# Four moves in a four-layer graph network: earlier register loads, GAT scores from folded weights, one-hot placing of the last expert, norms inside their sections

**Trace summary.** The page is one execution under the profiler, slowest core; times in us unless marked ns, Lnnn a source line. Parts: engine busy times, 40 slices in busy tenths (PEclk is TensorE's granted clock), DMA queues, the critical chain, the costliest instruction groups (busy, mean ns, idle before and its releaser), DMA issues. The chain is left out here.

```text
span 2029.4 us, 26209 instructions
## 1 busy us (share of the span) xinstructions
PE 1691.4 (83%) x8924; PEld 1036.5 (51%) x8925; DVE 794.5 (39%) x2027; ACT 481.3 (24%) x941; POOL 108.7 (5%) x173
## 2 busy tenths in 40 slices
PE   6598989999998899916989996678768999979973
PEld 3245564575474799913666644536213333355542
DVE  6455377611334544414454236422101111241555
ACT  2011224410110122201563115300213322221120
POOL 0011000000000022230000000000000000110000
PEclk9688999999999799957999997796979999979996
DMA  4131135100200577541000201016796399150000
GB/s 142 42 106 46 41 119 210 41 0 1 109 1 28 185 234 246 167 150 51 31 21 0 114 0 73 1 76 259 315 429 262 136 410 429 50 159 0 0 1 25
DMA packets 66780, 238.97 MB, mean 118 GB/s; under 512 B 13597, under 2 KB 17364, under 8 KB 59283
## 3 DMA queue, kind: packets, MB, share of 16 engines
q1 hardware_dynamic: 51565, 210.17, 27.4%
q0 software_dynamic: 15136, 27.77, 4.5%
HBM read 230.44 MB, written 7.43 MB: 117 GB/s over the span
## 5 line engine op out<-in xcount | busy, mean ns | idle before, releaser
L101 PE MATMUL psum<-a_second 128*125 128x512 f32 (+1 forms) x320 | 129.1, 561 | 2.9 <-DVE a_second L2320 2.2
L101 PE MATMUL psum<-a_h,a_u 125*125 125x257 f32 x400 | 95.9, 403 | 36.2 <-DVE a_first L2267 23.4
L98 PE MATMUL psum<-1_ident,1_xn_rows 125*128 125x125 f32 x120 | 23.0, 373 | 107.8 <-PEq L353 79.1
L101 PEld LDWEIGHTS psum<-a_h,a_u 125*125 125x125 f32 x400 | 79.7, 201 | 51.7 <-DVE a_first L2267 24.7
L833 DVE TENSOR_SCALAR a0e_ring<-a0e_node,a0e_key 125x625 f16 x198 | 69.9, 390 | 84.2 <-PE psum L649 77.9
L101 PE MATMUL psum<-a_W,1_xn_turned 128*125 128x512 f32 x200 | 96.6, 635 | 0.0
L101 PEld LDWEIGHTS psum<-a_second 128*125 128x125 f32 x320 | 58.1, 194 | 66.7 <-issue 62.8
L647 PE MATMUL psum<-a0e_ring,a0e_tables 125*128 x198 | 70.5, 413 | 19.9 <-DVE a0e_ring L833 12.3
L2619 PE MATMUL psum<-e_Wa,e_xgT 128*32 128x256 f32 x960 | 80.1, 389 | 3.5 <-DMA e_Wa<-in_L_ffn_W 3.5
L101 PE MATMUL psum<-a_W,a0l_H 128*125 128x512 f32 x190 | 82.3, 594 | 0.7 <-issue 0.7
L2599 PE MATMUL psum<-e_Wa,e_xgT 128*32 128x256 f32 x960 | 62.2, 401 | 22.3 <-DVE e_xgT L2826 15.1
(11 more groups left out here) (611 smaller groups left out, 2964.3 us busy)
## 6 DMA issues: line engine op xcount, KB each, us to landing
e_Wa<-in_L_ffn_W SPq DMA_DIRECT2D x28, 2048.0 KB, 18.6
e_Wb<-in_L_ffn_W SPq DMA_DIRECT2D x28, 2048.0 KB, 20.2
e_W<-in_L_ffn_W SPq DMA_DIRECT2D x16, 2048.0 KB, 12.4
1_xn_turned<-half_shares SPq DMA_DIRECT2D x16, 256.0 KB, 8.2
a_second<-in_L_gnn_W SPq DMA_DIRECT2D x1, 4096.0 KB, 12.6
a_W<-in_L_gnn_W SPq DMA_DIRECT2D x3, 1024.0 KB, 5.1
a_qkv<-half_shares SPq DMA_DIRECT2D x11, 256.0 KB, 3.6
a_W<-in_L_ffn_w_down POOLq DMA_DIRECT2D x1, 2816.0 KB, 16.0
```

Of the source, the lines that this page charges most:

```text
L98: last = nc.tensor.transpose(bank[0:rows, at:at + cols], terms[0], terms[1])
L101: last = nc.tensor.matmul(bank[0:rows, at:at + cols], lhs, rhs, start=(n == 0), stop=(n == len(terms) - 1))
```

**Timings so far.**

| what | us |
|---|---|
| median of 3 runs | 2030.32 (2026.96 to 2034.44) |
| profiled execution | 2031.14 |
| its span | 2029.4 |
| PE busy | 1691.4 |
| DVE busy | 794.5 |
| ACT busy | 481.3 |
| POOL busy | 108.7 |

**Reference program.**

```python
# layer 1: each of 8 experts takes its top 156 nodes
S = softmax(x @ Wg); G, I = top_k(S.T, 156)
new_x = zeros.at[I].add(G * (gelu(x[I] @ W1[e] + b1[e]) @ W2[e] + b2[e]))

# layer 2: two GAT layers of 4 heads x 256, then fc
h = (x @ W).reshape(N, 4, 256)
a_src = sum(h * att_src, -1); a_dst = sum(h * att_dst, -1)
e = leaky_relu(a_src[src] + a_dst[dst], 0.2)
alpha = softmax of e over the edges that end in one node
out = segment_sum(alpha * h[src], dst) + bias      # relu, second GAT, relu, @ fcW + fcb
# beside it a random-feature attention (Wq, Wk, omega, Wv, Wo) on the same normed rows
```

**Change tried.**

1. Layer 0: the 40 register loads are spread out. PE issues five after each of the eight tiles q2 to k4; DVE issues eight after line 789, eight after each line-794 product and eight among the line-800 keys.
2. Layer 1's attention stores the edge weights (`saved_AT`) at the end of SP's list; before, layer 2's first Block did.
3. Layer 1's experts: 96 reductions on DVE (`fold_attention`, 12 units of 8, two units in each of the iterations 1 to 6) multiply both GAT weight matrices with their attention vectors into `ahead.wa`; SP loads W of GAT 1 (2 MB), the vectors, and W of GAT 2 in pieces of 512 KB, from e = 4 on behind a wait for the folds. Masks and self loops are made here (PE, ACT, POOL). The last expert goes without store and gather: PE turns its one-hots (`turn_places`), multiplies them with the rows (`sum`), and DVE adds from PSUM. `turn(6)` goes ahead of `hidden(7)`. The norm follows tile by tile.
4. Layer 2: one Block. Scores come from PE (`scores(L)`, eight columns per tile), the 80 reductions are gone. `sources` of both pairs come early and have a buffer of their own (`wide_src`). Aggregates stand further ahead of each other with projections, queries and attention between; turning of outputs is shared by ACT and DVE; the last sums, turns and `fc` alternate. POOL adds the fc bias. The norm is inside, and the feed-forward keeps its SP and POOL Block and `turn_phase` alone.

The diff, cut to its core:

```diff
-            def load_steps(engine):
-
-                ends = [engine.value_load(step_i[k:k + 1, 1:2], min_val=2 * (k + 1), max_val=EDGE_TILES * (k + 1))
-                        for k in range(WINDOWS)]
+            def load_step(engine, steps, n):
+
+                ends, shifts = steps
+                k = n % WINDOWS
+                if n < WINDOWS:
+                    ends.append(engine.value_load(step_i[k:k + 1, 1:2], min_val=2 * (k + 1), max_val=EDGE_TILES * (k + 1)))
+                else:
+                    shifts.append(engine.value_load(step_i[k:k + 1, 0:1], min_val=-EDGE_TILES * WINDOWS,
+                                                    max_val=EDGE_TILES))
...
+                        if t >= 2:
+
+                            pe.wait_ge(sem["steps_known"], 1)
+                            for n in range(5 * (t - 2), 5 * (t - 1)):
+                                load_step(pe, steps, n)
                     for t in range(TILES):
                         project("k", t)
-                    pe.wait_ge(sem["steps_known"], 1)
-                    ends, shifts = load_steps(pe)
+                        for n in range(5 * (t + 3), 5 * (t + 4)):
+                            load_step(pe, steps, n)
+                    ends, shifts = steps
...
+                sync.dma_start(c.saved_AT, c.AT[:, :, :]).then_inc(sem["weights_saved"], 16)
+                sync.wait_ge(sem["weights_saved"], 16)
...
+                def turn_places():
+
+                    pe.wait_ge(sem["chosen"], EXP1)
+                    for i in range(2):
+                        for_act(("place", i), [turned(TOPC, ROWS, P[:, last_expert % 2, t, i * TOPC:(i + 1) * TOPC],
+                                                      c.ident[0:ROWS, 0:ROWS], at=128 * t) for t in range(4)])
+                    for_act(("place", 2), [turned(TOPC, ROWS, P[:, last_expert % 2, 4, i * TOPC:(i + 1) * TOPC],
+                                                  c.ident[0:ROWS, 0:ROWS], at=128 * i) for i in range(2)])
 
...
+                    if e == last_expert:
+                        turn_places()
                     output(e)
+                    if e == last_expert - 1:
+                        turn(e)
                     if e + 1 < EXP1:
                         hidden(e + 1)
-                    turn(e)
+                    if e != last_expert - 1:
+                        turn(e)
+                kept(("turn", last_expert, 1))
+                for t in range(TILES):
+                    for_dve(("sum", t), [product(ROWS, [(PT[0:TOPC, i, rows_of(t)], rows[:, last_expert % 2, i, :])
+                                                        for i in range(2)], DIM)])
 
...
+                def fold_attention(unit):
+
+                    k, layer2 = unit % CH, unit >= CH
+                    if unit == 0:
+                        dve.wait_ge(sem["gat_landed"], 16)
+                        dve.wait_ge(sem["att1_landed"], 32)
+                    if unit == CH:
+                        dve.wait_ge(sem["att2_landed"], 32)
+                    if layer2:
+                        dve.wait_ge(sem[f"stage_landed{unit % 2}"], 16 * ((unit - CH) // 2 + 1))
+                    weights = stage[:, unit % 2, :] if layer2 else ahead.W1[:, k, :]
+                    start = done.count
+                    for hd in range(GAT_HEADS):
+                        cols = slice(hd * GAT_HID, (hd + 1) * GAT_HID)
+                        for w in range(2):
+                            n = w * GAT_HEADS + hd
+                            nc.vector.tensor_tensor_reduce(
+                                out=junk[:, w, 0:GAT_HID], in0=weights[:, cols], in1=att[:, w, cols], scale=1.0, scalar=0.0,
+                                op0=ALU.mult, op1=ALU.add, accum_out=ahead.wa[:, unit, n:n + 1]).then_inc(done.sem, 1)
+                            if done.up() > start + 1:
+
+                                dve.wait_ge(done.sem, done.count - 1)
+                    dve.wait_ge(done.sem, done.count)
+                    nc.vector.engine_nop().then_inc(sem["att_folded"], 1)
...
-                combine(EXP1 - 1)
-                dve.wait_ge(sem["rows_added"], TILES * EXP1)
+                    if 1 <= e < last_expert:
+                        fold_attention(2 * e - 2)
+                        fold_attention(2 * e - 1)
+                dve.wait_ge(sem["rows_added"], TILES * last_expert)
+                for t in range(TILES):
+                    nc.vector.scalar_tensor_tensor(out=c.x[:, t, :], in0=take(("sum", t))[0:ROWS, :],
+                                                   scalar=gate[:, t, last_expert:EXP1], in1=c.x[:, t, :], op0=ALU.mult,
+                                                   op1=ALU.add).then_inc(sem["vector_freed"], 1)
+                    dve.wait_ge(sem["vector_freed"], for_vector.met)
+                    last = norm.take_stats(t)
+                    if t >= TILES - 2:
+                        norm.on_vector(dve, t - (TILES - 2), last)
+                dve.wait_ge(norm.rows_normed, TILES)
...
+                    if e >= 4:
+
+                        sync.wait_ge(sem["att_folded"], 2 * e - 4)
+                        if e == 4:
+                            for w, name in enumerate(["src", "dst"]):
+                                sync.dma_start(att[:, w, :], bcast(d[f"L2_gnn_att_{name}2"], 128)).then_inc(
+                                    sem["att2_landed"], 16)
+                        for b in range(2):
+                            sync.dma_start(stage[:, b, :], w_view(d["L2_gnn_W2"])[:, 2 * (e - 4) + b, :]).then_inc(
+                                sem[f"stage_landed{b}"], 16)
 
...
+                def scores(L):
+                    xT, chunks = [(c.xnT, CH), (outT, 2 * CH)][L]
+                    for_dve(("a", L), [product(ROWS, [(xT[:, k, rows_of(t)], wa[:, CH * L + k, :]) for k in range(chunks)],
+                                               2 * NH, at=2 * NH * t) for t in range(TILES)])
...
-        norm_phases(core, c, c.x, c.xn, c.xnT)
...
+                for t in range(TILES):
+                    (for_dve if t % 2 else for_act)(("xnT", t), turned_rows(t))
+                kept(("xnT", TILES - 1))
+                used(("xnT", TILES - 2))
+                scores(0)
+                project(0, 0, 0)
+                sources(0, 0)
+                for t in range(1, 4):
                     project(0, 0, t)
+                sources(0, 1)
+                project(0, 0, 4)
+                shifts(0, 0)
                 project(0, 1, 0)
-                sources(0, 0)
+                shifts(0, 1)
                 for t in range(1, TILES):
                     project(0, 1, t)
-                shifts(0, 0)
-                pe.wait_ge(sem["mix_landed"], 32)
...
+                for t in range(TILES):
+                    turn_out(0, t, 0, for_act)
+                    turn_out(0, t, 1, for_dve)
+                pe.wait_ge(sem["w20_landed"], 16)
+                kept(("turn", 0, 0, 0))
+                used(("turn", 0, 0, 1))
+                project(1, 0, 0)
+                kept(("turn", 0, TILES - 1, 0))
+                used(("turn", 0, TILES - 1, 1))
+                scores(1)
+                project(1, 0, 1)
+                sources(1, 0)
+                project(1, 0, 2)
+                project(1, 0, 3)
+                sources(1, 1)
+                shifts(1, 0)
+                project(1, 0, 4)
+                shifts(1, 1)
+                pe.wait_ge(sem["w21_landed"], 16)
                 project(1, 1, 0)
-                sources(1, 0)
...
-                def score(L, j):
-                    start = done.count
-                    for t in range(TILES):
-                        kept(("h", L, j, t))
-                        for hd in (2 * j, 2 * j + 1):
-                            for w in range(2):
...
-                    dve.wait_ge(done.sem, done.count)
-                    nc.vector.tensor_scalar(a_low[:, :, 2 * j:2 * j + 2], a[:, 0, :, 2 * j:2 * j + 2], 0.2, None,
-                                            ALU.mult).then_inc(sem["scored"], 1)
+                def score(L):
+                    bank = take(("a", L))[0:ROWS, 0:2 * NH * TILES].rearrange("p (t w n) -> p w t n", w=2, n=NH)
+                    step(nc.vector.tensor_copy(a[:, :, :, :], bank))
+                    dve.sem_inc(sem["vector_freed"], 1)
...
+                get(Wm["q"], w_view(d["L2_mix_Wq"]), "wq_landed")
+                get(bias[:, :], bcast(d["L2_gnn_b1"]), "bias1_landed")
+
...
-            norm_phases(core, c, c.x, c.xn, c.xnT)
+            turn_phase(core, c, c.xn, c.xnT, CH)
```

More of the change, by code:

```diff
@@ L1588, in _ @@
                                          at=EXP1 * t) for t in range(TILES)])
+                for t in range(2):
+                    masks(t)
                 pe.wait_ge(sem["shares_known"], 1)
@@ L1591, in _ @@
                 spread(1)
+                for t in range(2, TILES):
+                    masks(t)
                 gather(0)
```

660 lines of the change are left out of this document (339 added, 321 removed).

**Predicted.** Work off the other engines pays only where PE waits for it: 153 us of PE idle time. Terms -17.5, -39.5 (experts' loop and tail), -45 and -7.5 sum to -109.5 against 2031.1: 1921.6, taken as 1921; range 1904 to 1946.

**Effect.** Faster: a run takes 5.2% less time than it did.

The changed kernel takes 1924.05 us in the median (1923.62 to 1924.63, 4 runs); beside it the kernel before took 2028.64 (2025.09 to 2034.44, 4 runs). The ratio is 0.948, 95% interval 0.946 to 0.951: faster by 5.2%. The forecast of 1921 was 3 us low. The profiled execution spans 1922.1 us, 107.3 less than the 2029.4 of before. The time was won at four places, and each piece can be set against its term of the sum.

What follows compares the result with a forecast made beforehand.

Steps and rivals of the forecast that it cites:

- the signs that were named: New profile: PE at first window 57 to 61, experts' turns 23.8 apart, layer 2 waits under 5, clock near 1.00.
- Layer 0: Ahead of the first window: register loads spread under queued matmuls at 0.7 us each; -17.5 us, between 0 and -20.
- Loads in line: Rival, 12%: in layer 0 a load waits for PE's queue to empty, 18.4 us stay; kernel at 1939.
- The experts' loop: Layer 1's experts: the fold adds 5.6 us an iteration on DVE against 5.2 of slack; +2 us, from 0 to +10.
- slower: Rival, 2%: the fold sets the experts' pace, at 1.6 us per reduction against 0.35; kernel about 2045.
- The tail: From output(6) to layer 2's first turn: last store, gather, combine and three Blocks gone; -41.5 us.
- The walk: Tail of the experts, timed step by step from output(6) at 841.32 to layer 2's turn at 888.4 instead of 929.91.
- Layer 2: Layer 2's attention, first turn to last fc product: most of 55.5 us of PE waits go; -45 us, between -30 and -55.
- The 13 for the clock behind them: Layer 2's attention: work behind waits runs at a lower granted clock, 2.3 us at each of eight places, some 13 us.
- keeps waiting: Rival, 21%: in layer 2, DVE runs combine behind weigh, scores cost 0.165, 25 us of waits stay; kernel at 1936.
- The boundary: Between layer 2's attention and its feed-forward: 18.59 us of PE idle time become 11.1; -7.5 us.

Runs made afterwards that it cites:

- The DRAM kernel: The changed kernel with the last expert's rows again stored to DRAM and fetched back, without place turns or sums on PE; median 1936.93 us.
- the merged kernel: The changed kernel with layer 2's feed-forward turning its rows in the same Block as SP's first expert loads and POOL's constants; median 1920.8 us.

**Why the prediction was right, step by step.**

**The sum.** Each term came within 2.2 us of what it named, and the errors, -1, +2, 0, +1, -1 and +1 for the end, partly cancel. It is right by its steps and not only in its total, but inside layer 0 and inside layer 2 sizes were off that cancel, and that is luck. Of the signs that were named two did not come: one turn of the experts stands 26.25 behind the one ahead, and the granted clock in layer 2 is 0.96 and not near 1.00. The low end of the range is off as well: its terms make -124.5, so about 1906 and not 1904.

**Layer 0.** Right in mechanism: loads run beside queued matmuls. Their price was put at 0.7, between the two readings 0.63 and 0.76, and is 0.653 at most. The Trainium skill's floor of about 600 ns ("DMA: Bandwidth & Descriptors", section "Latency and other measured facts") agrees with that, and its consequence, loads wholly under a tile, is what came. At 0.7 PE comes at 60, measured is 55.51. Of these 4.5 us 1.0 is an earlier start of the projections (24.50 for 25.54); the other 3.5 are the last tile's five loads, which the forecast had left in the open and which lay under matmuls too. By luck 3.8 are given back: the first window's loop takes 27.6 (59.27 to 86.89) instead of 23.8. Two windows of the changed kernel in that loop:

```profile
59.30:69.30 10.00, 6.91 (x30) 2.70 (x28) 5.84 (x17) 0.60 (x1) 0.00 (x0) 0.79 0.37 149
69.30:79.30 10.00, 8.17 (x28) 2.83 (x27) 4.93 (x14) 0.00 (x0) 0.00 (x0) 0.50 0.00 0
```

The granted clock of TensorE falls from its upper level, 2.4 GHz, to the lower one, 0.50 in the rows, and is there for all of the second row's 10 us; in the first row, at 0.79, it fell some 6 us into the loop. In the kernel before, the first 10 us of the loop from 81.40 on had 0.96. Ahead of the loop PE was now busy without a break from 24.50 on, where before it had idled 18.36; what makes the clock fall earlier no run isolates. The v tile took 3.65, near the 3.46 of the forecast. *Loads in line* is excluded by the changed kernel itself: with loads behind eight of the tiles the 72 records still take 31.16.

**The experts' loop.** The forecast, +2 within 0 to 10, held at +4.2, but the reasoning about slack was incomplete. I compared the fold's 5.6 with 5.2 of slack ahead of one turn and let the gather's idle time absorb the rest. The idle time stands before the fold in program order, so it cannot take the fold up. The chain that counts spans two turns: 31.8 from a turn to the fetched rows, 3.4 for `combine`, 6 for the fold, some 9 to the turn after next, 50 us against two periods of 47.5; the 50.0 is what the trace shows from 768.93 to 818.95. The 31.8 is the one slow fetch; with the 26.6 to 29.4 of the first five experts before, the chain with the fold is 45 to 48, near the two periods at most. So it took the fold and the slow fetch together, and the forecast had let the new loads compete with weight loads only, not with the fetch. Of the 4.2 us 2.5 are the late turn, the rest records behind it at a lower granted clock (0.79 from 819 to 827). Moving the fold removed the slip, doubling it gave 22. The *slower* rival, that the fold sets the pace, has the right mechanism; its point of decision lies far off, since the kernel with twice the work, at 1947.87, is still 79 us below the 2027.06 of the kernel before beside it.

**The tail.** -41.3 for -41.5. The walk holds step by step: the place turns took 1.23 for 1.3, the sums 8.85 for 8.7. The DRAM kernel splits the term into 13 and 28.

**Layer 2.** -43.8 for -45, with two mis-sized pieces that cancel. Waits: 12 kept, 6.7 measured, so 48.8 left and not 43.5. The 13 for the clock behind them no run isolates. Scores: 8.8 taken for the 80 records, 12.47 measured, near the upper bound of 13.2, and 3.1 more on the tile behind. The chain from scores to weighed edges was put at 34 and ends 48.7 after the scores, at 1145.57:

```profile
1142.15 3.42 DVE L2357 TENSOR_TENSOR a_u<-a_u,1_edges_from_to 125x3125 f32<-125x3125 f32 x1 [1.69 <-ACT a_u L2204]
```

Its sources and tops follow PE's own order, and PE's sum starts at 1145.62. The order of work thus has no slack where I had counted 14 us; of these 7 were a miscount, since six of the seven tiles stand behind the scores and one ahead of them. The *keeps waiting* rival did not come, and the kernel with tiles ahead of the scores shows how near it stood: 26 us of waits by order alone. Whether DVE and GpSimd hold each other up, the rule of "SBUF — State Buffer", section "SBUF: two separate sides", in the Trainium skill, no run here settles: POOL's adds ended at 892.5, before the tops began at 893.76. Only in the kernel with the last expert through DRAM do the two meet, for 0.3 us, and there the first top took 0.94 instead of 0.81.

**The boundary.** -8.3 for -7.5. The remaining 10.29 is SP's issues and the norm's end, as the merged kernel shows.

**What to carry to other kernels.**

Put serial register work where the engine has matmuls queued, so many at a time as the queue covers; measure the price once by overfilling. Work added to an in-order engine should stand ahead of its longest wait, not behind it: the same 6 us per expert cost 4 us over the stage in one place and nothing in the other. Look also at what waits for that work: here it set when SP's loads went out, and so what the fetch ran beside. When a producer moves to another engine, what it earns is decided by how much independent work lies between it and its consumer, and by the chain's whole length, including the steps that follow the other engine's order.

**What the runs showed of the hardware.**

A register load on PE takes at most 0.653 us and does not wait for the matmuls queued ahead of it; 40 on DVE fit the same price (25.4 us from 33.02 to 58.38 in the kernel with DVE's loads put back, at most 0.63 each).

During a dense run of eight-column matmuls the granted clock was lower although PE shows no idle time: 0.69 over the 13 us of 80 records, 1.00 later. Thirty-two and forty-eight records cost 0.111 and 0.110 each, eighty 0.156, and the wide tile behind takes 8.8 to 10.1 instead of 7.03.

A wait of 2.25 us ahead of the last expert's turn was followed by 17.43 us for sums that take 8.85 in the changed kernel, at a granted clock of 0.50. That the wait alone brought the clock down is not shown.

Five indirect DMAs beside weight loads landed 14.0 us after issue in the median, the others of the changed kernel's first five experts 4.0 to 5.8; the DMA engines' mean busy share, as the profile counts it, was 1.04 from 768 to 801.
